# First layer of a four-layer graph kernel: three tiles of a chunk looked up by matrix products, the scatter's preparation moved one chunk back, first products in row groups

### What is the reference?

```python
src, dst = (edge_index[0], edge_index[1])
xs, xd = (x[src], x[dst])
def reflection(a, b):
    h = jax.nn.relu(jnp.concatenate([a, b], axis=1) @ W1.T + b1)
    return h @ W2.T + b2
def householder(v):
    vn = v / jnp.maximum(jnp.linalg.norm(v, axis=1, keepdims=True), 1e-12)
    return jnp.eye(d, dtype=v.dtype)[None] - 2.0 * vn[:, :, None] * vn[:, None, :]
F_s = householder(reflection(xs, xd))
F_d = householder(reflection(xd, xs))
L_sd = -jnp.einsum('eki,ekj->eij', F_s, F_d)
...
msg_s = coef[:, None] * jnp.einsum('eij,ej->ei', L_sd, xd)
msg_d = coef[:, None] * jnp.einsum('eji,ej->ei', L_sd, xs)
out = x - jnp.zeros_like(x).at[src].add(msg_s) - jnp.zeros_like(x).at[dst].add(msg_d)
```

### What was edited?

Of each chunk's 16 tiles 13 are still fetched by DMA and three by products (`pick0`, `keep_high0`, `fold0`, `put_in0`), from a table that now holds 17 columns a row. Remainder, weighing and one-hots of a chunk run inside the next chunk's `messages0`; TensorE's order becomes look-up of chunk c+2, `mlp0` of c+1, fold of c+2, scatter of c-1. The four first products of the perceptron use 32 rows each at four row positions, into three banks rather than two, and the bias product moves behind the second of them.

```diff
-PT = {1: 4, 2: 12, 3: 3}
+PT = {0: 3, 1: 4, 2: 12, 3: 3}
...
+CR = C + 1
+HR = H * CR
...
+        p_hid0 = [p_a, p_b, p_e, p_a]
...
-                gather_chunks(0, table0, (0,), lambda s, t, d: gat[:, s, t, 0:R0], CT)
+                gather_chunks(0, table0, (0,), lambda s, t, d: gat[:, s, t, 0:R0], CT - PT[0])
...
+                def ahead0(i, s, chunk, more=True):
+                    pack(i, s)
+                    hidden0(s, chunk)
+                    if more:
+                        put_in0(1 - s, chunk + 1)
+                    squares_late(s, chunk)
...
+                with act.Fori(0, PAIRS - 2) as j:
+                    parts0(2 * j + 1, (0,))
+                    ahead0(j + 1, 1, 2 * j + 3)
+                    parts0(2 * j + 2, (0,))
+                    ahead0(j + 2, 0, 2 * j + 4)
...
+                tiles0 = {0: (0, 1), 2: (2,), 4: (3,), 6: (4, 5), 7: (6,), 8: (7, 8), 9: (9, 10), 10: (11, 12), 11: (13,),
+                          12: (14, 15)}
...
+                def chunk0(c, i, s, chunk, i_behind=None, more=True):
+                    behind = i_behind is not None
+                    if behind:
+                        stage_low(i_behind, 1 - s, (0,)).then_inc(s_low[0], 1)
+                    if more:
+                        columns(0, i + 1, s, chunk + 2, range(B))
...
+                    def meanwhile(k):
+                        if behind:
+                            if k == 1:
+                                split_message(chunk - 1)
+                            if k in (3, 5):
+                                weigh_term(i_behind, 1 - s, chunk - 1, (k - 3) // 2)
+                        if more and k == 4:
+                            keep_high0(s, chunk + 2)
+                        if behind:
+                            for t in tiles0.get(k, ()):
+                                onehot_tile(0, chunk - 1, 1 - s, t)
...
-                            dve.wait_ge(s_p1, 2 * i + s + 1)
-                            c0.link(v.tensor_tensor(part_h[:, 1, 0].rearrange("p c t -> p t c"), m[:, :, 0, :],
-                                                    part_h[:, 0, 0].rearrange("p c t -> p t c"), ALU.subtract))
-                            dve.wait_ge(s_sfree[0], 2 * i + s + 1)
-                            for q in range(2):
-
-                                c0.link(weigh(stat_h[:, s, q], part_h[:, q, 0], i, s, 0))
-                            dve.sem_inc(s_stat[0], 1)
...
-                te.matmul(p_ab[s][0:EP, :], ones[0:1, :], b2r_0[0:1, :, :].unsqueeze(1).to_broadcast((1, CT, 2, C)),
-                          start=True, stop=False, skip_group_check=True)
                 pe.wait_ge(s_xts[0], i2 + 1)
                 for j in range(4):
-                    if j >= 2:
-
-                        pe.wait_ge(s_hs[0], i2 * 4 + j - 1)
-                    te.matmul(p_hid[j % 2][:, 0:4 * EP], w1_0[:, j, :],
-                              xt[:, :, :].rearrange("p q e -> p (q e)"), start=True, stop=True).then_inc(s_hp[0], 1)
+                    if j == 2:
+
+                        pe.wait_ge(s_hs[0], i2 * 4 + 1)
+                    rows = slice(2 * C * j, 2 * C * (j + 1))
+                    te.matmul(p_hid0[j][:, 0:4 * EP], w1_0[rows, j, :], xt[rows, :, :].rearrange("p q e -> p (q e)"),
+                              start=True, stop=True, tile_position=(2 * C * j, 0)).then_inc(s_hp[0], 1)
+                    if j == 1:
+                        te.matmul(p_ab[s][0:EP, :], ones[64:65, :],
+                                  b2r_0[64:65, :, :].unsqueeze(1).to_broadcast((1, CT, 2, C)),
+                                  start=True, stop=False, skip_group_check=True, tile_position=(64, 0))
...
+            def pick0(s, chunk):
+                pe.wait_ge(s_oht[0], chunk + 1)
+                pe.wait_ge(s_masked[0], chunk + 1)
+                pe.wait_ge(s_put_in[0], chunk + 1)
+                for k in range(2 * B):
+                    last = te.matmul(p_picked0, tabs_r[:, k % B, k // B, :], oht[0][:, s, k % B, :],
+                                     start=k == 0, stop=k == 2 * B - 1)
+                last.then_inc(s_picked[0], 1)
...
+                def ahead0(s, chunk, last=False):
+                    if not last:
+                        pick0(s, chunk + 2)
+                    mlp0(1 - s, chunk + 1)
+                    if not last:
+                        fold0(s, chunk + 2)
...
+                with pe.Fori(0, PAIRS - 2) as j:
+                    ahead0(0, 2 * j + 2)
+                    behind0(1, 2 * j + 1)
+                    ahead0(1, 2 * j + 3)
+                    behind0(0, 2 * j + 2)
```

More of the change, by code:

```diff
@@ L44 @@
 assert STEPS % DU == 1
-PT = {1: 4, 2: 12, 3: 3}
+PT = {0: 3, 1: 4, 2: 12, 3: 3}
 UNITS = {n: [(o, min(4, PT[n] - o)) for o in range(0, PT[n], 4)] for n in PT}
 UN = {n: len(UNITS[n]) for n in PT}
-RING = {1: 2, 2: 3, 3: 1}
+RING = {0: 1, 1: 2, 2: 3, 3: 1}
+CR = C + 1
+HR = H * CR
 DT = TILES // 8
@@ L197, in gnn_program @@
         fold_z = sb("fold_z", [NP, 2 * C])
-        tabs = sb("tabs", [NP, B, 2, H * C], F16)
+        tabs_r = sb("tabs", [NP, B, 2, HR], F16)
+        tabs = tabs_r[:, :, :, 0:H * C]
+        rank_i = sb("rank_i", [HR, 1], I32)
+        rank = sb("rank", [HR, 1])
+        high_r = sb("high_r", [HR, 1])
+        chan_r = sb("chan_r", [HR, 1])
+        fold_r = sb("fold_r", [HR, CR])
         istage = sb("istage", [EP, 2, 2, CT], I32)
@@ L294, in gnn_program @@
         s_p1 = sem("s_p1")
+        s_split0 = sem("s_split0")
         s_low = [sem(f"s_low{n}") for n in range(2)]
@@ L345, in gnn_program @@
         packed16 = packed[:, :, :, :, :].rearrange("p s t d c -> p (s t d c)").bitcast(F16)
-        oht = {1: part_of(hid16, 0, (2, B, PT[1] * EP))} | {
+        unused = stat_h[:, :, 2:4, :, :].rearrange("p s a k t -> p s (a k t)")
+        L0 = B * PT[0] * EP
+        oht = {0: unused[0:NP, :, 0:L0].rearrange("p s (b e) -> p s b e", b=B),
+               1: part_of(hid16, 0, (2, B, PT[1] * EP))} | {
             n: part_of(dig_p.bitcast(F16), 0, (2, B, PT[n] * EP)) for n in (2, 3)}
-        lob = {1: part_of(packed16, 0, (2, 2, PT[1] * EP))} | {
+        lob = {0: unused[0:HR, :, L0:L0 + 2 * PT[0] * EP].rearrange("p s (q e) -> p s q e", q=2),
+               1: part_of(packed16, 0, (2, 2, PT[1] * EP))} | {
             n: part_of(dig_g.bitcast(F16), 0, (2, 2, PT[n] * EP)) for n in (2, 3)}
+        masked0 = part_b[:, :, :, :].rearrange("p q c t -> p (q c t)").bitcast(F32)[0:HR, 0:PT[0] * EP]
+        p_picked0 = p_pick[0:HR, 0:PT[0] * EP]
+        p_folded0 = p_pick[0:EP, PT[0] * EP:PT[0] * (EP + CR)]
         masked3 = (prod[:, :, :, :].rearrange("p t a c -> p (t a c)")[0:NP, 0:2 * PT[3] * EP]
@@ L514, in sorted_order @@
                 load_starts(0)
-                with sp.Fori(0, BLOCKS) as o:
-                    store_running(0, o)
+                sp.wait_ge(s_digits, 32)
+                sp.wait_ge(s_zfree, BLOCKS)
+                load_digits(0, 0, first=True)
+                with sp.Fori(1, BP + 1) as k:
+                    load_digits(0, k)
+                with sp.Fori(0, BLOCKS - 2) as o:
+                    load_digits(0, o * BP + (BP + 1))
+                    store_running(0, o)
+                    with sp.Fori(2, BP + 1) as k:
+                        load_digits(0, o * BP + BP + k)
+                load_digits(0, (BLOCKS - 1) * BP + 1)
+                store_running(0, BLOCKS - 2)
+                with sp.Fori((BLOCKS - 1) * BP + 2, PAIRS) as i:
+                    load_digits(0, i)
+                store_running(0, BLOCKS - 1)
                 sp.wait_ge(s_rows, 2)
                 sp.dma_start(rows_of(table1), nh[:, :, :]).then_inc(s_tab, 16)
-                sp.wait_ge(s_digits, 32)
                 load_digits(1, 0, first=True)
@@ L590, in _ @@
             pool.iota(place_i[:, :], [[NP, B]], base=0, channel_multiplier=1).then_inc(s_const, 1)
+            pool.iota(rank_i[:, :], [[1, 1]], base=0, channel_multiplier=1).then_inc(s_const, 1)
             pool.wait_ge(s_in, 112)
@@ L695, in hidden0 @@
                     act.wait_ge(s_hp[0], i2 * 4 + j + 1)
-                    nc.scalar.activation(hid[:, j, :], p_hid[j % 2][:, 0:4 * EP], ACT.Relu,
+                    nc.scalar.activation(hid[:, j, :], p_hid0[j][:, 0:4 * EP], ACT.Relu,
                                          bias=b1c_0[:, 0:1]).then_inc(s_hs[0], 1)
@@ L791, in sorted_order, with put_in0 @@
             def sorted_order():
+                def put_in0(s, chunk):
+                    act.wait_ge(s_folded[0], chunk + 3)
+                    act.wait_ge(s_gfree[0], chunk + 1)
+                    nc.scalar.activation(gat[:, s, CT - PT[0]:CT, 0:CR],
+                                         p_folded0.rearrange("p (t c) -> p t c", c=CR),
+                                         ACT.Copy, scale=1.0 / SCALE16).then_inc(s_put_in[0], 1)
                 def pack(i, s):
-                    act.wait_ge(s_gat[0][s], (i + 1) * (CT * 16))
```

(183 more changed lines are left out.)

2 lines of the change are left out of this document (1 added, 1 removed).

### What does the profiler show before the change?

How to read it: one execution, slowest core, us unless ns; L and a number is a source line. 1 busy time by engine, 2 the same in 40 slices (tenths; PEclk the granted TensorE clock), 3 DMA queues, 4 the chain that set the end, 5 groups by cost and what they waited for, 6 DMA issues and landing times. The chain is left out here.

```text
span 3724.0 us, 51387 instructions
## 1 busy us (share of the span) xinstructions
PE 2802.4 (75%) x14642; PEld 2216.6 (60%) x14642; DVE 2756.3 (74%) x5590; ACT 983.3 (26%) x1768; POOL 2487.6 (67%) x2607
## 2 busy tenths in 40 slices
PE   5448988888889704888888786888657878878883
PEld 5426666666666603777777675444326666666762
DVE  8677877778787719888877876888725677776764
ACT  0012322222323203665655552000001112111210
POOL 0387777777777457777777773555426777777774
PEclk8568889888888756999989888999858989889986
DMA  3020100101010013111110001333201121211110
GB/s 107 10 95 8 22 8 8 22 8 22 8 22 8 4 29 101 21 21 19 21 20 18 18 18 46 107 109 108 92 2 36 31 44 27 47 45 30 46 28 23
DMA packets 149957, 135.58 MB, mean 36 GB/s; under 512 B 66113, under 2 KB 131947, under 8 KB 146722
## 3 DMA queue, kind: packets, MB, share of 16 engines
q1 hardware_dynamic: 73378, 108.51, 9.5%
q0 software_dynamic: 76544, 26.67, 6.0%
HBM read 104.99 MB, written 30.02 MB: 36 GB/s over the span
## 5 line engine op out<-in xcount | busy, mean ns | idle before, releaser
L604 POOL DMA_INDIRECT gat<-table,istage x2050 | 2064.1, 1007 | 661.8 <-issue 580.3
L1680 PE MATMUL p_ends<-onehot,stat_m 128*112 128x448 bf16 x4000 | 1031.6, 425 | 178.7 <-DVEq L1444 134.7
L1680 PEld LDWEIGHTS p_ends<-onehot,stat_m 128*112 128x112 bf16 (+1 forms) x4000 | 944.1, 305 | 251.2 <-issue 174.8
L994 DVE TENSOR_SCALAR onehot<-iota_lo,lstage 128x448 bf16<-128x448 f16 x1200 | 416.0, 360 | 35.0 <-PE p_ends L1680 35.0
L773 ACT ACTIVATE hid<-p_pair,b1c 128x512 f32<-128x512 f32 x200 | 137.6, 688 | 677.3 <-PE p_pair L1929 677.3
L604 POOL DMA_INDIRECT gat<-table2f,istage x200 | 204.6, 1023 | 157.8 <-ACT wide L839 102.5
L1803 PE MATMUL p_pair<-stat_m,tabs 112*112 112x512 f16 x800 | 198.3, 392 | 63.4 <-DVE stat_m L1347 63.4
L1995 PE MATMUL p_ends<-stat_m,tabs 112*112 112x384 f16 x400 | 108.9, 435 | 152.6 <-DVE stat_m L1347 152.6
L1949 PE MATMUL p_pair<-w2t,hid 128*128 128x256 f32 x800 | 220.6, 426 | 1.6 <-DVEq L1594 1.6
L725 ACT ACTIVATE ea<-iota_lo,lstage 128x448 f16<-128x448 f16 x200 | 122.1, 658 | 373.5 <-PE p_ends L1680 306.9
L1929 PE MATMUL p_pair<-xt,w1z 128*128 128x256 f32 x800 | 207.4, 382 | 0.5 <-ACT xt L769 0.5
(11 more groups left out here) (295 smaller groups left out, 4683.7 us busy)
## 6 DMA issues: line engine op xcount, KB each, us to landing
onehot<-digits_t SPq DMA_DIRECT2D x100, 336.0 KB, 3.8
gat<-table,istage POOLq DMA_INDIRECT x2050, 2.3
running<-wide SPq DMA_DIRECT2D x15, 1280.0 KB, 4.7
stat_m<-starts SPq DMA_DIRECT2D x10, 1600.0 KB, 6.4
packed<-digits_t SPq DMA_DIRECT2D x50, 224.0 KB, 4.0
onehot<-digits_t SPq DMA_DIRECT2D x50, 168.0 KB, 4.0
starts<-wide SPq DMA_DIRECT2D x1, 8000.0 KB, 23.5
ea<-in_edge_attr_dram SPq DMA_DIRECT2D x50, 125.0 KB
```

The costliest lines, as they stand in the source:

```text
L604: pool.indirect_dma_start(row(s, t, d), None, table, bass.IndirectOffsetOnAxis(istage[:, s, d, t:t + 1], 0)).then_inc(s_gat[n][s], 16)
L994: row = v.tensor_scalar(onehot_row(4, g, 0, k), iota_lo[0:EP, :], lstage[:, s, 0, t:t + 1], None, ALU.is_equal)
L1680: last = te.matmul(acc, masks[:, s, q, :, g * og + k], onehot_row(ring, g, d, k), start=False, stop=False, skip_group_check=True)
```

### How long did it take before?

| | |
|---|---|
| median of three runs | 3725.97 us |
| profiled execution: its own time / its span | 3725.79 us / 3724.0 us |
| mean granted TensorE clock, share of full speed | 0.834 |
| busy in the span: TensorE, VectorE, GpSimd, ScalarE | 2802.4, 2756.3, 2487.6, 983.3 us |
| 250 to 1250 us (first layer): TensorE, VectorE, GpSimd, ScalarE busy per 250 us | 215.9 to 219.5, 193.3 to 199.8, 190.8 to 192.4, 70.0 to 71.5 us |
| the same stretch: granted clock per 250 us | 0.82 to 0.86 |
| 1500 to 2000 us (second layer): granted clock per 250 us | 0.90 to 0.93 |

### Did it help?

New time over old: 1.0345, so slower.

The changed kernel takes 3852.86 us (median of four runs, 3852.19 to 3854.32) against 3724.39 us for the kernel before in the same comparison: a ratio of 1.0345, interval 1.0327 to 1.0363, 128 us slower. The profiled execution spans 3850.9 us against 3724.0.

The account below looks back on a forecast made before the run. GpSimd's 20.9 us a chunk gives way to TensorE's 18.9 us; fifty times 2.0 us is 100 us, discounted to 75, less about 12 for fill and drain: 63 us gained, 3663 us, range 3605 to 3722.

Parts of the forecast that it names:

- Sixteen gathers set the pace and thirteen will not: First layer, GpSimd: sixteen gathers need 20.9 us a chunk and set the pace; thirteen need 17.0 us.
- TensorE's wait for the weighed message goes and TensorE becomes the limit: First layer: remainder and weighing leave the chunk's end, ending TensorE's wait of about 2 us; TensorE then limits.
- Row groups save 0.95 us in the perceptron: First products: pairs in separate row groups should halve their 3.89 us, but ScalarE's activation between them leaves 0.95 us saved.
- The granted clock rises from 0.83 towards 0.91, because TensorE hardly waits: First layer, TensorE: granted clock rises towards the second layer's 0.91, giving about 0.8 us a chunk back on products.
- forecast at an unchanged clock: First layer, TensorE: 18.1 us a chunk plus look-ups and folds, less the row groups' saving, gives 19.7 us at today's clock.
- look-up products: TensorE, each first-layer chunk: eight look-up products at 0.264 us add 2.1 us.
- Three folds cost 0.4 us: TensorE, each first-layer chunk: three folds add 0.4 us.
- Start and end cost 12 us: First layer: a longer fill and drain, with the split table, cost about 12 us.
- The strongest slower way: TensorE's order binds: row groups save nothing, clock stays, look-ups wait for VectorE; 21.3 us a chunk, 3757 us; slower overall 0.13.

### Why was the prediction wrong?

The main cause: with the first products in row groups, TensorE's clock falls from 2.4 to 1.2 GHz just ahead of the perceptron's second products, and TensorE is what a chunk now waits for. In the changed kernel the second products take 6.7 us a chunk at a granted clock of 0.50. With the four first products alone put back over all 128 rows the second ones take 3.5 us at 1.00 and the kernel 3743.2 us rather than 3852.9, 110 us less. With the bias product also put back, from behind the first pair into the wait for ScalarE ahead of it (and two banks rather than three), the kernel takes 3674.8 us. So the row-group part as a whole costs 178 us, and the rest of the change gains 50 us on the kernel before (3724.9). With the row groups kept, putting the bias back alone gains nothing (3852.9 us).

Point by point, for one chunk:

- *Sixteen gathers set the pace and thirteen will not.* Right: of GpSimd's 305.7 us of idle time before gathers (500 to 1250 us) 194.2 now end with ScalarE freeing a buffer.
- *TensorE's wait for the weighed message goes and TensorE becomes the limit.* Right: no idle time stands before the scatters, and 1.5 us is left in a chunk of 22.95 us.
- *Row groups save 0.95 us in the perceptron.* From the start of the first products to that of the second it was 2.93 us after and 3.73 us before: 0.8 us saved, nearly as forecast. A pair and the bias ran in 1.13 us (733.77 to 734.90), where two whole-array products alone took 1.95 us. The Trainium skill, page "TensorEngine Tiling (Array Packing)", section "Theoretical Speedup", gives up to four times for contractions of at most 32 rows; by that the trace agrees in kind, as the pair ran side by side, but not in size.
- *The granted clock rises from 0.83 towards 0.91, because TensorE hardly waits.* This is the step that failed. From 500 to 1250 us it fell from 0.84 to 0.71 while TensorE's busy time rose (654 to 692 us). With the row-group part undone it rose to 0.92, as forecast. The forecast took less waiting to mean a higher clock and did not ask what the lighter products do to it, although the trace before already showed a fall in a chunk, at the end of the second products. Of the 3.3 us by which the chunk (22.95 us) missed the forecast at an unchanged clock (19.7 us), the second products are 3.0 us (6.73 against 3.73) and the folds 0.9 us (1.28 against 0.4); shorter look-up products give 0.75 us back (1.35 against 2.1).
- *Three folds cost 0.4 us.* This term was misread, though it is small: the rows of the last layer that it was taken from hold 90 records for 15 chunks of three folds, so three folds are six records and 0.75 us. With the row-group part undone they took 0.67 us at full clock, in the changed kernel 1.28.
- *Start and end cost 12 us.* With the row-group part undone they come to about 3 us: 47 chunks of 19.88 us rather than 21.06 are worth 55.5 us, and the first layer ends 52.3 us earlier. In the changed kernel start and end cost 17 us; from 200 to 300 us its granted clock was 0.50, before it was 0.69.
- *The strongest slower way* was a chunk of 21.3 us with an unchanged clock, 3757 us. The direction was named, the cause was not: the clock did not stay, it fell.

That the clock is the cause and not the added work is shown from two more sides. Row groups put alone into the kernel before bring the clock in the second products down to 0.64 with no look-up at all, and cost 10 us only (3734.7 us), because TensorE waited there anyway. And adding six products that sum zeros, in the two waits around the row-group products, makes the changed kernel 145 us faster (3707.6 us) with the second products at 3.76 us in the chunk read. Whether the thinner products or the waits beside them let the clock fall is not shown: the zeros fill the waits and add products of full width at once. The Trainium skill, page "TensorE: Matmul & The Clock Gate", section "What's actually happening", says that "the default state is throttled, and activity releases the throttle"; by that sentence the trace agrees, since added work brought the clock back.

One smaller wait was not forecast: four times between 300 and 1280 us VectorE waits for the look-up's digits to arrive, up to 7.3 us, and TensorE behind it, 14.2 us in all in the changed kernel and 31.4 us with the row-group part undone. What delays that transfer was not tried.

### What carries over to other kernels?

Price a lighter form of a TensorE operation by what runs behind it, not only by its own time: the row groups saved 0.8 us here and cost 3.0 us in the next products and 0.6 us in the folds. In a loop, look where in the round the granted clock falls; a change that moves the fall from an idle stretch into work on the path pays for it each round. Where waits around thin products can't be removed, work of full width in them, even useless work, may be worth its time, and it is a cheap test of the clock.

### What did the hardware show that was not expected?

The clock fell to 0.50 with no idle stretch of TensorE longer than about 0.8 us in the chunk, while the engine was busy for about nine tenths of the time. A one-row bias product of 1.1 us in the first of the two waits for ScalarE, the second left empty, did not hold it (second products at 0.50, 7.04 us); three 128-row products of zeros in each of the two did until near the end of the second products (3.76 us). Products whose stretch is filled by weight loads lose nearly the whole factor of two: 32 records of second products took 3.65 us at 1.00 and 6.92 us at 0.51, the folds 0.82 us at 1.00 and 1.44 us at 0.50.
